# Where TensorE issues the scores of a round in a two-attention transformer layer

## The edit

The scores go one step ahead.

The scores of round r + 1 are issued at the head of step 4r - 1, ahead of that step's `turn`, `values` and `job`, rather than at the head of step 4r. Round 1's scores stay where they were, right behind those of round 0; from round 2 on every round's scores move. No instruction is added or taken away, and the order on the other engines is as it was.

```diff
             scores(0)
+            scores(1)
             for s in range(LAST_STEP + 1):
-                if s % 4 == 0 and s // 4 + 1 < ROUNDS:
-                    scores(s // 4 + 1)
+                if s % 4 == 3 and (s + 1) // 4 + 1 < ROUNDS:
+                    scores((s + 1) // 4 + 1)
                 if s == 0:
                     pe.wait_ge(first_act, 2)
                 if s < GROUPS:
                     turn(s)
```

## The program it belongs to

```python
NH = 16; HD = H // NH                      # H = 256
def attention(q, k, v, mask):
    scores = jnp.einsum('bhqd,bhkd->bhqk', q, k) / jnp.sqrt(jnp.float32(HD))
    scores = scores * mask - 10000.0 * (1.0 - mask)
    probs = jax.nn.softmax(scores, axis=-1)
    return jnp.einsum('bhqk,bhkd->bhqd', probs, v)
ln_out = layernorm(hidden_states, ln1_s, ln1_b)
q, k, v = jnp.split(ln_out @ w_qkv + b_qkv, 3, axis=-1)
ctx = merge_heads(attention(split_heads(q), split_heads(k), split_heads(v), ltor_mask))
x = hidden_states + ctx @ w_ao + b_ao
ln_out = layernorm(x, ln2_s, ln2_b)
q = ln_out @ w_q + b_q
k, v = jnp.split(encoder_states @ w_kv + b_kv, 2, axis=-1)
ctx = merge_heads(attention(split_heads(q), split_heads(k), split_heads(v), cross_mask))
x = x + ctx @ w_co + b_co
# ... then layernorm and the MLP
```

## The kernel as it stood

| | before |
|---|---|
| time, median of 3 (lowest to highest) | 1068.36 us (1067.61 to 1068.52) |
| the profiled execution: its time, its span | 1064.11 us, 1062.4 us |
| mean granted clock of TensorE, share of full speed | 0.965 |
| TensorE matmuls, busy over the span | 956.8 us (90%) |
| VectorE, ScalarE, GpSimd, busy over the span | 668.0, 563.2, 419.6 us |
| first to last scores of this layer | 826.7 to 980.5 us |
| busy in 910 to 990 us (80 us): TensorE, VectorE, ScalarE, GpSimd | 69.01, 57.24, 71.38, 57.04 us |

### Profiler output for the unedited kernel

The page is one execution under the profiler, slowest core; times in us unless marked ns, Lnnn a source line. Parts: engine busy times, 40 slices in busy tenths (PEclk is TensorE's granted clock), DMA queues, the critical chain, the costliest instruction groups (busy, mean ns, idle before and its releaser), DMA issues. The chain is left out here.

```text
span 1062.4 us, 21806 instructions
## 1 busy us (share of the span) xinstructions
PE 956.8 (90%) x7141; PEld 794.8 (75%) x7141; DVE 668.0 (63%) x1755; ACT 563.2 (53%) x1592; POOL 419.6 (39%) x477
## 2 busy tenths in 40 slices
PE   6968898799999999997999999999788788888789
PEld 5734556599998989975999999998578565665468
DVE  3277887556556665575565556557784677667492
ACT  2357775454455544532544554554341688888640
POOL 2188974502202222035022112200432897776360
PEclk9879999899999999998999999999899899999899
DMA  3420001101001110010011000000410000000001
GB/s 112 128 81 1 2 1 52 50 31 41 11 30 39 39 39 10 31 40 20 22 40 35 16 30 10 0 0 1 144 38 2 1 1 2 2 2 2 1 1 40
DMA packets 30579, 30.47 MB, mean 29 GB/s; under 512 B 2955, under 2 KB 29478, under 8 KB 30502
## 3 DMA queue, kind: packets, MB, share of 16 engines
q1 hardware_dynamic: 29158, 28.34, 8.7%
q10 hardware_dynamic: 1344, 1.15, 0.3%
HBM read 28.43 MB, written 1.05 MB: 28 GB/s over the span
## 5 line engine op out<-in xcount | busy, mean ns | idle before, releaser
L1530 ACT ACTIVATE la_probs<-bank,la_nmax 128x129 f32<-128x129 f32 x256 | 92.1, 365 | 227.0 <-DVE la_nmax L1610 227.0
L1618 DVE COPY la_probsT<-bank 128x256 f32<-128x256 f32 x128 | 53.8, 420 | 156.4 <-PE bank L1423 156.4
L1313 POOL CAST la_wo_hi<-la_wo_raw 128x512 fp32r<-128x512 f32 x16 | 11.0, 685 | 348.5 <-PE bank L89 348.3
L87 PE MATMUL bank<-la_wo_hi,la_o_lo 128*128 128x256 f32 x256 | 82.6, 323 | 1.2 <-DVE x L1641 1.2
L2276 ACT ACTIVATE at_probs<-at_masked,at_nmax 128x128 f32<-128x128 f32 x256 | 82.0, 407 | 2.7 <-DVE at_nmax L2355 2.7
L1626 DVE TENSOR_SCALAR la_probs_n<-la_probs,la_rinv 128x129 f32<-128x129 f32 x256 | 79.8, 355 | 4.5
L1436 PE MATMUL bank<-la_probsT,la_v 128*128 128x128 f32 x512 | 79.4, 278 | 2.9 <-DVE la_o_lo L1634 2.4
L1409 PE MATMUL bank<-la_kT,la_qT 128*128 128x130 f32 x512 | 78.9, 276 | 1.9 <-ACT la_qT L1514 1.0
L87 PE MATMUL bank<-la_w_hi,ctx_lo 128*128 128x256 f32 x256 | 72.4, 283 | 1.6 <-ACT la_v L1521 1.6
L863 POOL TENSOR_TENSOR a_masked<-a_masked,a_nmax 128x512 f32<-128x512 f32 x64 | 65.3, 1040 | 19.8 <-DVE a_nmax L1058 18.1
L89 PE MATMUL bank<-la_w_hi,ctx_hi 128*128 128x256 f32 x256 | 72.4, 283 | 0.0
(11 more groups left out here) (300 smaller groups left out, 2949.4 us busy)
## 6 DMA issues: line engine op xcount, KB each, us to landing
la_w_raw<-in_L_xattn_wq SPq DMA_DIRECT2D x16, 256.0 KB, 2.9
la_w_raw<-in_L_xattn_wk SPq DMA_DIRECT2D x16, 256.0 KB, 3.2
la_w_raw<-in_L_xattn_wv SPq DMA_DIRECT2D x16, 256.0 KB, 3.6
la_wo_raw<-in_L_xattn_wo SPq DMA_DIRECT2D x16, 256.0 KB, 2.7
L_xattn_w_fc<-in_L_xattn_w_fc SPq DMA_DIRECT2D x2, 1024.0 KB, 10.0
L_xattn_w<-in_L_xattn_w SPq DMA_DIRECT2D x2, 1024.0 KB, 9.5
ctx_tok<-in_ctx ACTq DMA_DIRECT2D x1, 1024.0 KB, 8.2
x<-in_x SPq DMA_DIRECT2D x1, 1024.0 KB, 8.2
```

The lines of the kernel that those rows point to most:

```text
L87: pe.matmul(out, ll, rh, start=start and k == 0, stop=False)
L1530: ins = act.activation(probs[:, b % 2, h, 0:S + 1], SB[b % 2][:, h * T:h * T + S + 1], ACT.Exp, bias=nmax[:, b % 2, h:h + 1], accum_out=de ...
L1618: dve.tensor_copy(probsT[:, (b - LT) % 2, :], TB[:, 0:2 * S]).then_inc(turned_out, 1)
```

## A guess before measuring

The prediction took the back and forth between ScalarE and TensorE to bound the kernel. About 1.0 us a pair, over six to seven pairs, was summed to some 5 to 6 us, giving 1073.4 us, range 1068.8 to 1076.0 us.

## Measured

The kernel now needs 0.74% more time.

| | before | after |
|---|---|---|
| time, median of 17 runs each (lowest to highest) | 1066.86 us (1065.26 to 1071.09) | 1074.30 us (1069.84 to 1080.65) |
| ratio, 95% interval | 1 | 1.0074 [1.0056, 1.0092] |
| the profiled execution: its time, its span | 1064.11, 1062.4 us | 1080.16, 1078.4 us |
| mean granted clock of TensorE in it | 0.965 | 0.951 |

The change makes the kernel slower by 0.74%. The profiled execution of after is one of its longest: four of the 17 runs took 1080 us, at a mean clock of 0.949 to 0.951, and eleven took 1072.7 us to 1077.9 us. So differences are read from this trace only where its clock is full, and a second profile of the same kernel (1072.42 us) is used further down.

The account below looks back on a forecast made before the run.

Parts of the forecast that it names:

- The bound: In these 16 rounds ScalarE and TensorE wait on each other; the path from scores to maximum runs a round ahead.
- The terms for a pair: Projection of values 0.61 us later, about 0.3 us regained; projection of queries 0.73 us later; about 1.0 us a pair.
- the idle gaps: TensorE's waits at the turn of step 4r - 1: 0.54 us with values, 0.42 us with queries, taken off 1.15 us.
- the 0.3 us of the values: ScalarE's wait for results in the step after the values, about 0.3 us, claimed to be regained from the 0.61 us delay.

## Review

### Why the prediction was right, and where its sum was not

**What was forecast came about.** The forecast was 1073.4 us, slower, and 1074.3 us was measured against 1066.86 us for the kernel before. The main cause of the loss is that 1.08 us of scores now stand ahead of the projections of values and queries, for which ScalarE waits, and so every pair of rounds with projections takes longer: 21.89 us instead of 21.31 us at full clock. That is the largest of three terms, some 3.2 us of 6.7 us in the profile that took 1072.4 us. Two runs show the cause. With the scores moved to just ahead of the projection, behind the turn, ScalarE's wait for the projection of values grew from 1.13 to 2.21 us and the pair took 22.92 us, though the turn was not held up. And with TensorE's clock kept at full by repeated transposes the pair still took 21.85 us and the kernel 1071.0 us, 0.6% above the kernel before.

**The bound was right.** The prediction said that ScalarE and TensorE set the pace between them, and that the path of scores, mask, shift and maximum has time in hand. GpSimd's wait for the mask went from 0.38 us to none in one round of the pair and from 1.12 to 0.83 us in the other, and nothing was gained.

**The terms for a pair were too large.** The prediction put the delay at 0.61 us for values and 0.73 us for queries, and about 1.0 us for the pair. (Six to seven pairs of 1.0 us are 6 to 7 us, and not the 5 to 6 us that it wrote.) The delay was 0.52 and 0.63 us, counted from the same group of exponents to the eviction (7.10 to 7.62 us and 7.17 to 7.80 us), since the scores hold the turn for 1.08 us, not for their 1.15 us: less the idle gaps, 1.08 - 0.54 = 0.54 us and 1.08 - 0.42 = 0.66 us. More came back behind it than the 0.3 us of the values: the eviction of results starts only 0.13 us later after the values (0.52 us less 0.39 us) and 0.48 us later after the queries (0.63 us less 0.15 us), since in the kernel before it stood a little behind the exponents, and after it does not. The sum is 0.61 us a pair, by the period 0.58 us, and six pairs came to 3.2 us in the profile that took 1072.4 us.

**Two terms were not seen, and made up for it.** The prediction took the front of a round to have time in hand everywhere, as it has in rounds 7 and 8. In rounds 1 and 2 GpSimd is busy 9.6 to 9.9 of each 10 us (830 to 870 us in the kernel before), the fourth mask of round 1 comes late, and in the new place TensorE stands still for 2.41 us in front of round 2's scores. That lengthened the first spacing of value evictions by 2.1 us. With that one call moved alone the kernel took 1065.7 us against 1065.4 us for the kernel before; its trace kept 1.5 us of the delay, and the interval of that ratio, 0.9983 to 1.0020, holds such an amount but not 3 us. So the time does not show what the stand-still costs. With that one call left in its old place, TensorE stood still for 2.35 us one round later.

The other term is the clock. In a profile of the changed kernel that took 1072.4 us one pair held a stretch at half clock and took 1.42 us more; in the profile that took 1080.2 us one such pair took 24.63 us, 2.7 us more. In the kernel before no stretch between 840 and 990 us was at half clock. So the forecast met the time partly because a sum that was too large for the pairs stood in for a stand-still and a clock that it left out. It was also lucky in its base: it added 5.0 us to 1068.36 us, the median of three runs, and measured were 7.4 us on top of 1066.86 us, the median of seventeen.

**What stays open.** How much of the median is the clock's is not settled: the kernel with the repeated transposes (the filled kernel) had a ratio of 1.0060 [1.0040, 1.0080] to the kernel before, the changed one 1.0074 [1.0056, 1.0092] and 1.0072 [1.0038, 1.0106]. By the traces it is 1.4 us for a short stretch and 2.7 us for a long one. Measured against the filled kernel, whose clock was full and whose seven spacings were 5.2 us longer than before, it is some 1.5 us in the profile that took 1072.4 us (6.7 us longer) and some 4.7 us in the one that took 1080.2 us (9.9 us longer); the fill also adds work of its own. With round 2's scores left in place and the others moved, without a fill, the kernel took 1076.7 us: the stand-still had moved, and three pairs held a stretch at half clock.

### What to carry to other kernels

An engine's order decides who waits: work that nobody waits for belongs behind the work that another engine is waiting for, even where it could be done sooner, and "it only moves into an idle gap" holds only up to the length of the gap (0.54 and 0.42 us here, for 1.08 us of work). A call that moves ahead in an in-order engine has to be looked at in each round, the first ones above all, where one-off work of other engines can make its input late. Where a time is met, the terms are still to be checked one by one.

### What the runs showed of the hardware

TensorE's clock fell to half with no long wait in front of it. In the profile of the changed kernel that took 1072.4 us it was granted in full up to 905 us, TensorE had been busy for 1.62 us of the 3 us before that, in short pieces with no single wait over 0.66 us, and the clock was 0.72 and 0.71 in the two windows behind. The scores that had kept TensorE at work at the head of that step were now done a step sooner. With transposes repeated in their place TensorE was busy for 9.01 us of 900 to 910 us instead of 8.19 us, and the clock stayed at 1.00.

That is not enough to say what makes it fall. In that same profile the stretches that answer to this one in three other pairs (880.1 to 883.1, 925.3 to 928.3 and 947.1 to 950.1 us) were just as busy, 1.62 us of 3 us, and the clock stayed at 1.00 behind them. The stand-still ahead of round 2's scores was followed by a clock of 0.50 over 846 to 849 us in the profile that took 1080.2 us (2.41 us of standing still), and by 1.00 throughout 840 to 860 us in the one that took 1072.4 us (2.40 us).

The Trainium skill says in "TensorE: Matmul & The Clock Gate", Part 1, that the clock is gated between 1.2 and 2.4 GHz by how busy TensorE has been. The trace agrees on the two levels, 0.50 and 1.00; that activity alone decides between them the equally busy stretches do not show. The Trainium skill's section on oscillation in the same page tells of long waits for data between bursts; the fall at 905 us is of another kind, since the longest single wait ahead of it was 0.66 us.
